# Attention and MLP merged into one stage, with array-part matmuls for scores and weighing

## The edit

Attention and MLP become one unrolled stage. A group's MLP is cut into 12 chunks over two halves of 256 tokens, and chunks stand between the steps of the attention turns of later groups, 19 chunk places after their own group began. All PSUM jobs of the stage go through one ring of 6 banks, besides the 2 banks of scores. Scores are computed by 32 matmuls a turn, each on a 32-row, 64-column part of the array (one sequence, one head), from a plain copy of q; weighing by 32 matmuls a turn on 64x64 parts. ScalarE copies q and k whole; VectorE divides by the row sums in one instruction for each of two banks. x is a ring of 4 groups: finished groups go to DRAM and are read back for the rotation, later groups are loaded when a place is free. The elimination updates the next pivot row locally as well, so that its broadcast can be issued earlier. The rotation transposes x without the copy that it made before.

```diff
-VW = 2 * D + 1
+VW = D + 1
...
-ELIM_ATT, ELIM_MLP = 5, 3
+T = H // 4
+XR = 4
+HT = TG // 2
+FP = (FT + 1) // 2
...
-            for g in range(GROUPS):
+            for g in range(XR):
...
-            dve.memset(st.q_diag[:], 0.0).then_inc(prepared, 1)
...
 class Elimination:
+        if k + 1 < RK:
+            self.wait_row(pool, k + 1)
+        if k + 1 < RK:
+            pool.tensor_scalar(self.factor_t[:], nxt[:, k:k + 1], st.minus_one[:], self.pw[:, 1:2], ALU.mult, ALU.mult)
+            pool.tensor_scalar(self.factor_s[:], nxt[:, P + k:P + k + 1], st.minus_one[:], self.inv[:], ALU.mult, ALU.mult)
+            pool.drain()
+            pool.tensor_tensor(self.row_update[:, 0:P], row[:, 0:P], self.factor_t[:].to_broadcast([P, P]), ALU.mult)
+            pool.tensor_tensor(self.row_update[:, P:self.W], self.chosen[:], self.factor_s[:].to_broadcast([P, RK]), ALU.mult)
+            pool.drain()
+            pool.tensor_tensor(nxt, nxt, self.row_update[:], ALU.add)
+            pool.drain()
...
+CHUNKS = 12
+MLP_BEGINS = CHUNKS + 3 * 2 + 1
+FC1_OF = ((0, 1), (2,), (3, 4))
+FC2_OF = (((0, range(0, 6)),), ((0, range(6, 9)), (1, range(0, 3))), ((1, range(3, 9)),))
+SLOTS = [(g, t) for g in range(GROUPS + 2) for t in range(T) if CHUNKS * g + 3 * t < MLP_BEGINS + CHUNKS * GROUPS]
+def chunk_at(g, t, c):
+    n = CHUNKS * g + 3 * t + c - MLP_BEGINS
+    if n < 0 or n >= CHUNKS * GROUPS:
+        return None
+    mg, i = divmod(n, CHUNKS)
+    half, i = divmod(i, 6)
+    return (mg, half, None, FC1_OF[i]) if i < 3 else (mg, half, FC2_OF[i - 3], None)
...
+def layers(nc, st, io, elim):
+                        if 2 <= g and g + 2 < GROUPS:
+                            n, slot = g - 2, (g - 2) % XR
+                            sp.dma_start(io["mid"][:, n * GP:(n + 1) * GP, :], st.x[:, slot * GP:(slot + 1) * GP, :]
+                                         ).then_inc(mid_out, 16)
+                            sp.wait_ge(mid_out, 16 * (n + 1))
+                            sp.dma_start(st.x[:, slot * GP:(slot + 1) * GP, :],
+                                         io["x"].rearrange("(q b) l c -> (b l) q c", b=2)[:, (g + 2) * GP:(g + 3) * GP, :]
+                                         ).then_inc(x_in, 16)
+                    elim.sp(sp, j + 2)
...
+            def take(job, tile, t):
+                ring.wait_full(act, job)
+                act.copy(tile[:, t % 2, :], ring.bank(job)[:]).then_inc(ring.free_of(job), 1)
+            def take_qk(at):
+                if at:
+                    take(("q",) + at, q_t, at[1])
+                    take(("k",) + at, k_t, at[1])
...
+            def gelu(g, t, c):
+                at = chunk_at(g, t, c)
+                if at is None or at[3] is None:
+                    return
+                mg, half = at[:2]
+                for j in at[3]:
+                    job, n, fs = ("fc1", mg, half, j), nth_pair(mg, half, j), in_pair(j)
+                    if n >= 2:
+                        act.wait_ge(g_lo_done, n - 1)
+                    ring.wait_full(act, job)
+                    if j == 0 and n > 0:
+                        before = (mg, 1) if half else (mg - 1, 3)
+                        ring.wait_full(act, ("fc2",) + before)
+                    src = ring.bank(job)[:, 0:len(fs) * HT]
+                    act.activation(g32[:, j % 2, 0:len(fs) * HT], src, ACT.Gelu_apprx_tanh)
+                    act.activation(g_hi[:, fs[0]:fs[-1] + 1, :].rearrange("p f l -> p (f l)"), src, ACT.Gelu_apprx_tanh
+                                   ).then_inc(ring.free_of(job), 1)
...
+                    src = ring.bank(job)[:, 0:2 * GP * VW].rearrange("p (i g d) -> p i g d", g=GP, d=VW)
+                    heads = o[:, :, 4 * t * D:4 * (t + 1) * D].rearrange("p g (i w d) -> p w i g d", w=2, d=D)
+                    dve.reciprocal(rsum[:, w], src[:, :, :, D]).then_inc(inverted, 1)
+                    dve.wait_ge(inverted, turn(g, t) * 2 + w + 1)
+                    dve.tensor_tensor(heads[:, w], src[:, :, :, 0:D],
+                                      rsum[:, w].unsqueeze(3).to_broadcast([P, 2, GP, D]), ALU.mult
+                                      ).then_inc(ring.free_of(job), 1)
...
+            def score(at, w):
+                if not at:
+                    return
+                g, t = at
+                n = turn(g, t)
+                if w == 0:
+                    ring.wait_taken(pe, ("q", g, t))
+                    ring.wait_taken(pe, ("k", g, t))
+                    if n > 0:
+                        pe.wait_ge(less_max, n)
+                else:
+                    pe.wait_ge(half_scored, n + 1)
+                    for b in range(2):
+                        tok = slice((2 * p + b) * L, (2 * p + b + 1) * L)
+                        for i in range(2):
+                            rows = slice(DP * (2 * i + w), DP * (2 * i + w + 1))
+                            out = scores[L * b:L * (b + 1), i, p * P + w * L:p * P + (w + 1) * L]
+                            mm = pe.matmul(out, q_t[rows, t % 2, tok], k_t[rows, t % 2, tok], start=True, stop=True)
+                mm.then_inc(half_scored if w == 0 else scored, 1)
...
+                for w in range(2):
+                    ring.wait_free(pe, ("o", g, t, w))
+                    ring.wait_taken(pe, ("pt", g, t, i))
+                        at = (i * GP + p) * VW
+                        for b in range(2):
+                            for w in range(2):
+                                rows, cols = slice(L * w, L * (w + 1)), slice(L * b, L * (b + 1))
+                                mm = pe.matmul(ring.bank(("o", g, t, w))[cols, at:at + VW],
+                                               prob_t[rows, i, p * P + L * b:p * P + L * (b + 1)],
+                                               va[rows, p, 2 * t + i, b, :], start=True, stop=True)
+                                if i == 1 and p == GP - 1 and b == 1:
+                                    mm.then_inc(ring.full_of(("o", g, t, w)), 1)
...
+            def up(mg, half, pairs):
+                norm.wait_acts(pe, (MLP, mg))
+                for j in pairs:
+                    job = ("fc1", mg, half, j)
+                    ring.wait_free(pe, job)
+                    for i, f in enumerate(in_pair(j)):
+                        mm = product(pe, ring.bank(job)[:, i * HT:(i + 1) * HT], hm, slice(half * HT, (half + 1) * HT),
+                                     (st.w1_hi, st.w1_lo, st.w1_r), slice(f * P, (f + 1) * P), True)
+                    mm.then_inc(ring.full_of(job), 1)
+            def down(mg, half, steps):
+                for p, fs in steps:
+                    job, tok = ("fc2", mg, 2 * half + p), slice(p * P, (p + 1) * P)
+                    out = ring.bank(job)[:, 0:C]
+                    if fs[0] == 0:
+                        ring.wait_free(pe, job)
+                        pe.matmul(out, st.ones2[:], st.b2[:], start=True, stop=False)
+                    for f in fs:
+                        pe.wait_ge(g_lo_done, nth_pair(mg, half, f // 2) + 1)
+                        pe.matmul(out, g_hi[:, f, tok], st.w2_hi[:, f, :], start=False, stop=False)
+                        pe.matmul(out, g_hi[:, f, tok], st.w2_lo[:, f, :], start=False, stop=False)
+                        mm = pe.matmul(out, g_lo[:, f, tok], st.w2_hi[:, f, :], start=False, stop=(f == FT - 1))
+                    if fs[-1] == FT - 1:
+                        mm.then_inc(ring.full_of(job), 1)
...
+            for g, t in SLOTS:
+                chunk(g, t, 0)
+                if g < GROUPS:
+                    transpose_prob(g, t)
+                if t == 0 and 1 <= g <= GROUPS:
+                    transpose_o(g - 1)
+                if t == 1 and g + 1 < GROUPS:
+                    norm.transposes(pe, (ATTENTION, g + 1))
+                if t == 2 and 1 <= g <= GROUPS:
+                    norm.transposes(pe, (MLP, g - 1))
+                if t == 2 and g + 1 < GROUPS:
+                    norm.wait_acts(pe, (ATTENTION, g + 1))
+                project_qk(turn_after(g, t, 2))
+                if g < GROUPS:
+                    weigh_v(g, t)
+                score(turn_after(g, t, 1), 0)
+                chunk(g, t, 1)
+                score(turn_after(g, t, 1), 1)
+                if t == 0 and 1 <= g <= GROUPS:
+                    project(g - 1)
+                if t == 3 and g + 1 < GROUPS:
+                    project_v(g + 1, range(GP))
+                chunk(g, t, 2)
...
+            rotation_moves(sp, rotation[:], io, rotation_in, to_dram=False)
+            for i in range(XR, GROUPS):
+                n = order[i]
+                sp.dma_start(group(i), io["mid"][:, n * GP:(n + 1) * GP, :]).then_inc(back_in[n], 16)
...
-            def stage_x(g):
-                act.copy(x_s[:], st.x[:, bass.ds(g * GP, GP), :]).then_inc(copied, 1)
...
```

More of the change, by code:

```diff
@@ L667, in sp @@
     def sp(self, sp, k):
[L669 to L673, removed]
+        if k >= RK:
+            return
```

(242 more changed lines are left out.)

793 lines of the change are left out of this document (280 added, 513 removed).

## The program it belongs to

```python
ada = silu(c) @ W_ada + b_ada          # six shifts, scales, gates per sequence
h = layernorm(x) * (1 + scale_msa) + shift_msa
q, k, v = split(h @ W_qkv + b_qkv)     # 16 heads, D = 18
o = softmax((q * D**-0.5) @ k.T) @ v   # 64 x 64 scores per sequence and head
x = x + gate_msa * (o @ W_proj + b_proj)
h = layernorm(x) * (1 + scale_mlp) + shift_mlp
x = x + gate_mlp * (gelu(h @ W_fc1 + b_fc1) @ W_fc2 + b_fc2)   # 1152 wide
U, _ = qr(P)                           # 288 x 64
R = expm(skew(silu(c) @ W.T + b))      # one 64 x 64 per sequence
z = x @ U
out = x + (z @ R - z) @ U.T
```

## Baseline

| what | value |
|---|---|
| median of 3 runs | 929.86 us (925.1 to 931.3) |
| profiled execution, its own time | 926.05 us |
| span of the profile | 924.3 us |
| TensorE busy | 837.5 us (91%), 5481 matmul records |
| VectorE busy | 578.0 us (63%) |
| ScalarE busy | 391.7 us (42%) |
| GpSimd busy | 373.5 us (40%) |
| granted TensorE clock, mean | 0.946 of full speed |

### Profiler output for the unedited kernel

One profiled execution on the slowest core, in us unless ns is written; L12 is line 12 of the kernel. 1 busy time (PEld: TensorE's weight loads), 2 busy tenths in 40 slices (PEclk: granted clock), 3 DMA queues, 4 the chain that ended last, 5 costly groups with the idle time before them and its releaser, 6 DMA issues. The chain is left out here.

```text
span 924.3 us, 16935 instructions
## 1 busy us (share of the span) xinstructions
PE 837.5 (91%) x5481; PEld 733.3 (79%) x5481; DVE 578.0 (63%) x1312; ACT 391.7 (42%) x767; POOL 373.5 (40%) x853
## 2 busy tenths in 40 slices
PE   5816998699999999999999997899999999996997
PEld 1406998689999999999999996789889988983554
DVE  3794645376877777786859596655765675532443
ACT  0433587245354454453544542532443254222330
POOL 1135276133344443443434443544555455541000
PEclk9855899799999999999999999999999999997997
DMA  5852000203121213121212112312221222120122
GB/s 194 287 169 46 1 0 0 50 6 39 10 35 11 36 9 38 9 34 13 34 11 27 18 11 51 63 11 36 34 34 9 36 35 35 9 36 4 51 77 77
DMA packets 53520, 38.98 MB, mean 42 GB/s; under 512 B 24136, under 2 KB 52428, under 8 KB 53426
## 3 DMA queue, kind: packets, MB, share of 16 engines
q1 hardware_dynamic: 49266, 33.89, 21.4%
q10 hardware_dynamic: 4224, 4.72, 1.5%
HBM read 25.34 MB, written 6.96 MB: 35 GB/s over the span
## 5 line engine op out<-in xcount | busy, mean ns | idle before, releaser
L1210 PE MATMUL scores<-k_t,q_diag 128*128 128x64 f32 x1024 | 119.0, 274 | 1.9 <-ACT q_diag L1022 1.9
L1210 PEld LDWEIGHTS scores<-k_t,q_diag 128*128 128x128 f32 x1024 | 117.0, 192 | 4.3 <-ACT q_diag L1022 2.8
L683 POOL COPY square_k<-pivot_rows 128x1 f32 (+1 forms) x64 | 12.9, 201 | 216.7 <-DMA pivot_rows<-elim 216.7
L1044 ACT COPY prob_t<-att_ps 128x512 f32<-128x512 f32 x64 | 34.4, 589 | 137.3 <-PE att_ps L1220 137.3
L799 PE MATMUL mlp_ps<-h_parts,w_hi 128*128 128x512 f32 x288 | 90.6, 396 | 1.7 <-DVEq L732 1.7
L799 PE MATMUL att_ps<-h_parts,wqk_hi 128*128 128x512 f32 x256 | 86.3, 418 | 4.5 <-issue 4.5
L1411 PE MATMUL mlp_ps<-w_lo,g_hi 128*128 128x288 f32 x288 | 85.1, 295 | 0.0
L1412 PE MATMUL mlp_ps<-w_hi,g_lo 128*128 128x288 f32 x288 | 85.1, 295 | 0.0
L1410 PE MATMUL mlp_ps<-w_hi,g_hi 128*128 128x288 f32 x288 | 85.0, 295 | 0.0
L1367 DVE TENSOR_TENSOR g_lo<-g,g_hi 128x512 fp32r<-128x512 f32 x72 | 49.4, 708 | 46.0 <-ACT g_hi L1353 46.0
L1022 ACT COPY q_diag<-att_ps 32x512 f32<-32x512 f32 x128 | 73.7, 576 | 5.9 <-PE att_ps L799 4.7
(11 more groups left out here) (228 smaller groups left out, 1954.1 us busy)
## 6 DMA issues: line engine op xcount, KB each, us to landing
gate<-gates SPq DMA_DIRECT2D x32, 288.0 KB, 4.9
x<-in_x_dram ACTq DMA_DIRECT2D x8, 576.0 KB, 8.4
out_dram<-x SPq DMA_DIRECT2D x8, 576.0 KB, 3.0
pivot_rows<-elim SPq DMA_DIRECT2D x64, 64.0 KB, 3.7
l_room<-in_L_cond_W_dram SPq DMA_DIRECT2D x1, 2268.0 KB
pivot_rows<-elim SPq DMA_DIRECT2D x64, 32.0 KB, 3.6
ada_room<-in_L_cond_W_ada_dram SPq DMA_DIRECT2D x1, 1728.0 KB
stage<-in_L_cond_W_fc_dram SPq DMA_DIRECT2D x1, 1296.0 KB
```

The costliest lines, as they stand in the source:

```text
L1044: act.copy(prob_t[:, i, :], jobs.bank(g, job)[:]).then_inc(jobs.free_of(g, job), 1)
L1210: mm = pe.matmul(scores[:, i, tok], q_diag[:, t % 2, i, s, :, :], k_t[:, t % 2, tok], start=True, stop=True)
```

## A guess before measuring

TensorE was taken to bound both merged stages. From 929.9 us, less 18 for filled idle time, 17 for array parts and 7 for the dropped copy, gives 888; plus 7 for bank waits, forecast 895 us, range 840 to 985 us.

## Timing with the edit

Run time went up by 5.4%.

The kernel became slower: 976.93 us (976.0 to 985.25) against 929.73 us, ratio 1.0536 with a 95% interval of 1.0468 to 1.0604. The span of the profile is 974.1 us. First the page of the kernel after: busy time of each engine, and the granted clock in 40 slices.

The account below looks back on a forecast made before the run.

Parts of the forecast that it names:

- the array parts: Scores and weighing: 4096 records at 40 ns, from half the rotation's 100 ns less overlap; 164 us in all, 17 us less.
- merging fills half of the idle time: Merged attention and MLP: of 36 us of TensorE idle time, half is filled, saving 18 us.
- new waits on the shared banks: Shared ring of PSUM banks in the merged stage: new waits add 7 us.
- The forecast's way to a slow kernel: Scores and weighing: parts overlap partly, 65 ns a record, 86 us more, about 990 us; chance of slower by over 1%: 0.34.
- halves of 256 tokens are neutral for fc1: fc1 in the MLP: twice as many records, half as long, replace the 512-column ones; no change in time.
- The 7 us for the dropped copy of x: Start of the rotation: dropping the copy of x returns most of a 7.3 us wait, counted as 7 us less.
- the elimination, which the forecast said has room: Elimination: said to have room, with no time counted for it in the sum.

## Review

### Why the forecast of 895 us was wrong

**The main cause.** The kernel took 976.9 us instead of 929.7 because the merged order makes TensorE wait more often, and most of these waits leave it at the lower clock for the work behind them. From the first transposes to the last fc2 the idle time of TensorE rose from 25 to 115 us and the mean granted clock fell from 0.99 to 0.89. Counted from each record's start to the next, the sum of that stage is 670 us before, plus 90 us of idle time, plus 49 us of records at the lower clock, plus 16 us of other longer records (10 of them fc1 in halves), less 93 us of work that the array parts saved: 732 us measured. From the last fc2 to the end the kernel then took 12 us less than before. Merging without the parts, with scores and weighing at their old cost, measured 1062 us, 137 us above the kernel before. With both the MLP's layer norm taken earlier and extra matmuls in some of the waits, the merged kernel measured 934.6 us beside 925.1, so edits aimed at these waits and the clock behind them took back over four fifths of the loss.

**Step that failed: merging fills half of the idle time.** The forecast counted 36 us of idle time in attention and MLP, of which 25 us lie between the first transposes and the last fc2, and credited 18 us of it. The idle time rose by 90 us instead. The forecast looked at how much idle time there was to fill, and not at which dependences the new order would make tight. Each group's MLP begins as soon as attention's residual, the layer norm, the transposes and the split of the input allow, and TensorE waits at each of these joints with work queued behind the wait that did not depend on it. At one wait of 3.08 us for the MLP's normalised tile, until 537.17 us, the next group's projections to q and k stood next in order, and their last input had been ready since 527.4 us. Per group that is about 3 us for the normalised tile, 3 us for the last part of the input and 2 us twice for a PSUM bank. For new waits on the shared banks the forecast had put 7 us; they measured 27.5 us (14.6 and 12.9). The first group and a half have attention without MLP. There one turn's scores are asked for only a step before its probabilities, and the chain of maximum (1.23 us), subtraction (1.22) and exponential (1.06) stood open: waits of 3.7 to 5.7 us.

**Step left out: the clock.** The forecast had no term for it, since the clock of attention and MLP was 0.98 to 0.99 in the profile before. In the merged stage pairs of 512-column products started 0.85 us apart behind a wait of 3.08 us and 0.47 us apart a few microseconds later. Extra matmuls whose results nobody reads, put ahead of known waits, raised the clock of the run from 0.887 to 0.93 and took 26 us off. By the starts in the trace, records at the lower clock cost 57 us in the merged stage and 6 us in the stages before. The Trainium skill, "TensorE: Matmul & The Clock Gate", section "HAM oscillation — how this bites in real kernels", tells of a kernel whose every wait sends the clock back to its lower rate; the 0.81 of the first groups here agrees, though 3 of the 35 longer waits had no spell of low clock beside them.

**Term of the sum mis-sized: the array parts.** The forecast was 40 ns a record, 17 us less; measured were 22 ns for scores and 18 ns for weighing, 99 us less by the busy time of the groups (93 us by starts). The bound taken from an existing 64x64 form, 100 ns a record, was that of successive products on the same rows; here they alternate between row groups and column groups. In weighing typically four records start 6 to 7 ns apart, each 0.21 us long, and some 38 ns later the next four; the full-array records of before started 110 ns apart. Which part each of the four is on, the trace does not tell. The Trainium skill, same page, section "The mechanism", says that a weight load overlaps with running matmuls only where the row group differs; the 100 ns on the same rows and the 18 ns here go the same way. Its section "Wait — 56ns, not 53.3ns?" gives about 25 ns as the least distance of two starts; the 18 ns a record here are below that (a float32 matmul leaves two records, 36 ns), and the measurement decides. The forecast's way to a slow kernel, parts that overlap badly (65 ns a record; 990 us, or 998 with the forecast's own 7 us for the banks), came near the measured time by luck: the parts were good, and the waits made the loss.

**Busy time saved is not time saved.** The parts alone, in the old two stages, took 903.4 us beside 924.5: 21 us for 99 us of work. With shorter scores TensorE came to the next group's layer norm before it was ready, waited 28 us for it in attention, and the clock of that stage fell to 0.91. In the merged order the same parts were worth 83 us. There most waits hang on joints between stages of the work and not on the length of the scores: with full-array scores the merged stage still idled 89 us, against 115 us with the parts.

**What held, and what only seemed to.** That halves of 256 tokens are neutral for fc1 held nearly: at full clock a pair of 256-column products mostly starts 0.24 us after the pair before it, where a pair of 512 columns took 0.47, but over all its records fc1 would need 128 us in place of 118 at full clock, some 10 us more (read from the trace; halves were not timed by themselves). The 7 us for the dropped copy of x came out in size, by luck. The wait before the rotation's first transposes fell from 7.3 to 1.3 us, but the copy was the smaller part of it, as the profile before shows:

```profile
833.45 0.29 PE L1412 MATMUL mlp_ps<-w_hi,g_lo 128*128 128x288 f32 x1
...
838.93 0.45 POOL L700 TENSOR_TENSOR elim<-elim,update 128x128 f32<-128x128 f32 x1
839.80 1.15 ACT L1477 COPY x_s<-x 128x1152 f32<-128x1152 f32 x1 [22.20 <-PEq L1302]
...
841.00 2.39 PE L1562 MATMUL rot_ps<-ident,x_s 128*128 128x128 f32 x10 [7.26 <-ACT x_s L1477]
```

Behind the last fc2 the elimination on GpSimd still ran for 5.6 us, and only then came the copy of 1.15 us. So the elimination, which the forecast said has room, had none at that place. In the merged kernel it ended 43 us before the last fc2, and GpSimd waited 124.5 us in all for the layer norm's variance. From its first transposes on, the rotation took 77.3 us instead of 83.3, at a granted clock of 0.93 instead of 0.87.

**A cost that was not foreseen.** GELU and exp now alternate on ScalarE, and each change loads a table: 51 loads of 1283 ns each. With exp in place of GELU, which removes them, the merged kernel took 964.5 us, some 11 us less. Most of the 65.5 us of loads thus fall where ScalarE has time.

### What to carry to other kernels

Before two stages with full engines are interleaved, list the joints of the new order (last producer, chain, first consumer) and put as much independent work between them as the chain is long, on every engine; the idle share of the old stages says nothing of the new waits. A TensorE wait of 2 to 5 us is to be priced with the slower records behind it. Cheaper matmuls pay only as far as the chains that feed the next ones have slack, so the change of form and the change of order are worth timing apart.

### What was not expected of the hardware

Products on alternating parts of the array ran at 18 to 22 ns a record in float32, against 116 to 120 ns for the full-array forms that they replace. Extra matmuls whose results nobody reads, put in front of known waits, made the merged kernel 26 us faster. An activation table load took 1283 ns, 51 times; the Trainium skill, "ScalarE: Activation LUTs", section "What ACT_TABLE_LOAD costs", gives the same 1283 ns.
